# Decoder layer on one core: another order of the third probability transposes around the two key transposes

## The chip, the cores and the metric

The kernel runs on one core of a Trainium2 chip. The metric is the device time of one execution in microseconds (us). A core has five engines that matter here, each with its own instruction stream: PE (TensorE, the matmul engine, with its weight loads listed apart as PEld), DVE (VectorE), ACT (ScalarE), POOL (GpSimd) and SP (SyncE, which issues the DMAs). They wait for one another by semaphores.

## The reference

One pre-norm decoder layer on 32 sequences of 128 tokens and width 512, in fp32:

```python
x = x + attn(layernorm(x))                  # 16 heads of 32, rotary, causal
x = x + xattn(layernorm(x), ctx, pos)       # 32 heads of 16, axial rotary, keys from a context of width 256
x = x + ffn(layernorm(x))                   # 1408 hidden, silu gate, weights quantized to integers
```

The part in question is the softmax attention: scores, exponentials, and the product of the probabilities with the values. For that product the probabilities (queries by keys) have to be transposed, and for the scores the rotated queries and keys have to be transposed too. All these transposes are matmuls against an identity matrix on PE, from SBUF into a bank of PSUM, from which another engine copies the result back to SBUF.

## The kernel before, in words

The first phase (`attention_phase`) works through the 32 sequences one after another; the second (`ffn_phase`) does the feed-forward part in blocks of four sequences. In the first phase each engine runs a function `turn` with the numbers of several sequences at once: `sq` is the sequence whose self-attention is done, `cq` the one before it, whose cross-attention is done, and `nx` the one after, whose projections are made. Five turns are written out and 27 are a loop over `c`; in 30 turns both `sq` and `cq` are there. The order on each engine is written by hand, line by line, and nothing reorders it.

In each of these turns three sets of scores are turned into probabilities: "1" (self-attention), "2a" and "2b" (the two halves of the cross-attention heads). Each set fills the four PSUM banks `S[0]` to `S[3]`; DVE takes the row maxima, ACT the exponentials into `prob`, PE transposes `prob` back into the same banks, and DVE (banks 0 and 2, `even_copies`, L1215) and ACT (banks 1 and 3, `odd_copies`, L1025) copy them to `probT`. Then the next set of scores may be written into the banks (`collect`, a wait for these copies).

A transpose of a 128-row tile is done in two halves of 64 rows, and two tiles are done at a time: the first halves take rows 0 to 63 of one tile and rows 64 to 127 of the other, the second halves take the remaining rows of each (`swap`). Eight transposes make such a group of halves. Between the first and the second halves of a pair stands a semaphore (`halves_d`): the second halves wait until the first ones have been written (`first_halves_end`; the wait is at L564 to L565 for probabilities and at L589 to L590 for two other tiles). In the loop the wait's value is a register, so a small register instruction stands ahead of each.

The place that the change touches is `transpose_keys_and_probs`, at the end of a turn. There the rotated keys `k2` (into bank `TC`) and `k1` (into bank `PA`) are transposed as one pair, together with the third set, "2b", which is two pairs: banks 0 and 1, and banks 2 and 3. I call the groups K1 and K2 (first and second halves of the keys), A1 and A2 (of banks 0 and 1) and B1 and B2 (of banks 2 and 3). The order before is K1, A1, K2, B1, A2, B2. Ahead of it PE does `attend2("2a")` (L654, values times probabilities); behind it come three matmuls of the value projection (L672), the transposes of `z2` (L498), and at the start of the next turn `collect("2b")` and `scores1` (L522 and L527).

What is waited for around it: K1 waits for the rotated keys from POOL (`rope_sum`, L399), A1 and B1 for the exponentials of their banks. K2 releases `k1` to ACT (copy to `kT1`, L1072) and `k2` to DVE (copy to `RA["k2"]`, L1415). Behind these copies, in program order, stand ACT's and DVE's copies of the banks of "2b". POOL makes the key pairs (L421) from DVE's copy.

Of the kernel before, what the change touches and what calls it, by code (L numbers as in the profile page):

```python
# [138 lines left out]
def attention_phase(nc, fp32, fp32r, ALU, ACT, AX, x, ctx_in, pos, consts,  # L139
                    wq1, wk1, wv1, wo1, wq2, wkv2, wo2, bout, x2_dram, shared_f, shared, ident, mhalf_c, ffn):  # L140
    es = ExitStack()
    with es:
# [131 lines left out]
        def is_first(q):  # L274

            return isinstance(q, int) and q == 0

        def kind(u):

            return int(u[0])  # L280

        def nth(u, q):

            return q if u == "1" else 2 * q + (u == "2b")
# [210 lines left out]
        def _(pe):  # L495
# [48 lines left out]
            def first_halves_end(last):  # L544

                last.then_inc(halves_d, 1)
                crossed["n"] += 1
                return crossed["base"] + crossed["n"]

            def halves_of_probs(u, pair, swap):  # L550
                for i in range(G):
                    for half, rows in enumerate(HALVES):
                        c = 2 * pair + (half ^ swap)
                        last = nc.tensor.transpose(S[c][:, i * P + rows.start:i * P + rows.stop],  # L554
                                                   prob[rows, c, i, :], ident[rows, rows])
                return last

            def first_halves_of_probs(u, q, pair):
                pe.wait_ge(p_r[kind(u)], G * nth(u, q) + 2 * pair + 2)
                pe.sem_inc(gate, 1)  # L560
                return first_halves_end(halves_of_probs(u, pair, 0))

            def second_halves_of_probs(u, pair, ready):
                pe.wait_ge(halves_d, ready)  # L564
                pe.sem_inc(gate, 1)  # L565
                halves_of_probs(u, pair, 1).then_inc(pT_d[kind(u)], 2)
# [16 lines left out]
            def first_halves_of_two(tiles):  # L583
                pe.sem_inc(gate, 1)
                return first_halves_end(halves_of_two(tiles, 0)[1])

            def second_halves_of_two(tiles, ready):

                pe.wait_ge(halves_d, ready)  # L589
                pe.sem_inc(gate, 1)  # L590
                second, first = halves_of_two(tiles, 1)
                return first, second

            def transpose_keys_and_probs(sq, cq, nx):
                keys = ((TC, RA["k2"]), (PA, RA["k1"]))
                pe.wait_ge(rot["k2"], sq + 1)
                if is_first(sq):
                    pe.wait_ge(riT_r[1], 1)
                pe.wait_ge(rot["k1"], nx + 1)
                keys_ready = first_halves_of_two(keys)  # L600
                if cq is not None:
                    ready = [first_halves_of_probs("2b", cq, 0)]
                k2, k1 = second_halves_of_two(keys, keys_ready)
                k2.then_inc(rT_d["k2"], 1)
                k1.then_inc(rT_d["k1"], 1)
                if cq is not None:
                    ready.append(first_halves_of_probs("2b", cq, 1))
                    for pair in range(2):
                        second_halves_of_probs("2b", pair, ready[pair])

            def transpose_query_z1_and_probs(sq, cq, nx, oq):
                tiles = ((PA, RA["q2"]), (PC, z1))
# [98 lines left out]
            def turn(sq, cq, nx, nz, oq):  # L711
# [90 lines left out]
                if has_s:  # L802
                    transpose_keys_and_probs(sq, cq, nx)
# [1025 lines left out]
```

## Time and profile before

| | |
|---|---|
| median of 3 runs | 1657.49 us (1656.73 to 1662.46) |
| the profiled execution, its own time | 1660.14 us |
| its span, first to last instruction | 1658.4 us |
| PE busy | 1612.2 us, 97% of the span |
| DVE busy | 1161.4 us, 70% |
| ACT busy | 967.2 us, 58% |
| POOL busy | 548.9 us, 33% |
| mean granted clock of PE | 0.992 |

The span is one execution seen by the profiler; 1.7 us of that execution lie around it. PE is far ahead of the other engines, in both phases. The profile's length of a single matmul is from its start to the end of its result; matmuls overlap, so that the time a group costs is read from the start of one group to the start of the next.

### The profile page before, as it was taken

The numbers are of one execution on the slowest core, as the hardware profiler recorded it, in microseconds if no ns is written. First come the engines' busy times: TensorE is split into PE (matmuls) and PEld (weight loads), VectorE is DVE, ScalarE is ACT, GpSimd is POOL, SyncE is SP. The second block draws the span as 40 slices with busy tenths as digits, with TensorE's granted clock in tenths as the row PEclk, the third lists the DMA queues.
The fourth block names the chain that finished last, engine by engine and source line by source line (L and its number), as shares of the span: only waits on it lengthen the run. The fifth ranks groups of instructions, "written<-read, shape, count | busy, mean of one in ns | idle before, by whom it ended". The sixth has DMA issues, their size and how long they took to land. (4 is left out here: it accounts for less than half of the span.)

```text
span 1658.4 us, 42381 instructions
## 1 busy us (share of the span) xinstructions
PE 1612.2 (97%) x15332; PEld 1262.7 (76%) x15332; DVE 1161.4 (70%) x2087; ACT 967.2 (58%) x3876; POOL 548.9 (33%) x535
## 2 busy tenths in 40 slices
PE   6899999999999999999999999988999999999997
PEld 4677777777777777777777777766888888888885
DVE  7788888888888888888888888786644344444332
ACT  6477777777777776777777776774422222222221
POOL 4344443444444443444444444431011011011011
PEclk9899999999999999999999999998999999999999
DMA  6011111111110101111111111024221021120110
GB/s 218 29 32 32 37 30 55 30 30 37 47 38 30 37 30 55 30 30 37 43 42 30 37 30 40 17 72 149 93 77 50 27 76 33 43 76 25 51 51 26
DMA packets 55098, 81.00 MB, mean 49 GB/s; under 512 B 4880, under 2 KB 25488, under 8 KB 55056
## 3 DMA queue, kind: packets, MB, share of 16 engines
q1 hardware_dynamic: 55056, 80.43, 15.1%
q8 instruction: 28, 0.46, 0.1%
q14 instruction: 14, 0.11, 0.0%
HBM read 63.63 MB, written 16.78 MB: 48 GB/s over the span
## 5 line engine op out<-in xcount | busy, mean ns | idle before, releaser
L957 ACT ACTIVATE prob<-bank,nmax 128x128 f32<-128x128 f32 x1536 | 540.2, 406 | 146.3 <-DVE nmax L1209 142.5
L957 ACT ACTIVATION_READ_ACCUMULATOR prob<-bank,nmax 128x1 f32 x1536 | 377.1, 246 | 0.0
L1621 PE MATMUL fbank<-shared,piece_hi 128*128 128x512 f32 x1152 | 280.3, 394 | 0.0
L1209 DVE TENSOR_REDUCE nmax<-bank 128x4 f32<-128x512 f32 x376 | 233.5, 682 | 51.5 <-PE bank L537 42.7
L1621 PEld LDWEIGHTS fbank<-shared,piece_hi 128*128 128x128 f32 x1152 | 215.8, 187 | 53.2
L399 POOL TENSOR_TENSOR rope_buf<-rope_buf 128x512 f32<-128x512 f32 x128 | 165.7, 1304 | 128.1 <-DVE rope_buf L1162 128.0
L1773 DVE SCALAR_TENSOR_TENSOR h<-fbank,su_c,sil 128x512 f32<-128x512 f32 x88 | 65.9, 749 | 200.7 <-PE fbank L1621 197.2
L1707 ACT ACTIVATE sil<-fbank,sg_c 128x512 f32<-128x512 f32 x88 | 60.5, 688 | 175.4 <-PE fbank L1621 172.3
L1713 ACT ACTIVATE h_h<-h 128x512 fp32r<-128x512 f32 x88 | 55.6, 632 | 175.2 <-DVE h L1773 175.2
L449 POOL TENSOR_TENSOR cn_l<-cn,cn_h 128x512 fp32r<-128x512 f32 x64 | 82.8, 1294 | 204.0 <-DVE cn L1201 204.0
L513 PE MATMUL bank<-shared,z1T_h 128*128 128x512 f32 x520 | 141.4, 413 | 4.4 <-ACT shared L940 2.6
L554 PE MATMUL bank<-ident,prob 64*128 64x64 f32 x2976 | 135.8, 226 | 1.4 <-ACT prob L957 1.4
L1604 POOL TENSOR_TENSOR xr<-xr,ys 128x512 f32<-128x512 f32 x32 | 40.2, 1290 | 288.9 <-DVE ys L1793 288.9
L1215 DVE COPY probT<-bank 128x512 f32<-128x512 f32 x186 | 119.1, 682 | 23.7 <-PE bank L554 23.7
L554 PEld LDWEIGHTS bank<-ident,prob 64*128 64x128 f32 x2976 | 115.6, 139 | 25.1 <-issue 24.4
L1025 ACT ACTIVATE probT<-bank 128x512 f32<-128x512 f32 x186 | 101.3, 600 | 46.1 <-PE bank L554 46.1
L513 PEld LDWEIGHTS bank<-shared,z1T_h 128*128 128x128 f32 x520 | 94.1, 191 | 40.2 <-issue 18.7
L1636 PE MATMUL fbank<-piece_hi,h_h 128*128 128x512 f32 x288 | 115.2, 400 | 0.5 <-DVE h_l L1776 0.5
L1636 PE MATMUL fbank<-piece_hi,h_l 128*128 128x512 f32 x288 | 113.7, 395 | 0.0
L1776 DVE TENSOR_TENSOR h_l<-h,h_h 128x512 fp32r<-128x512 f32 x88 | 62.9, 714 | 61.5 <-ACT h_h L1713 61.5
L421 POOL TENSOR_TENSOR kT<-rope_buf,cst 128x512 f32<-128x512 f32 x62 | 63.2, 1041 | 67.2 <-DVE rope_buf L1415 67.2
L537 PE MATMUL bank<-kT,qT 32*128 32x256 f32 x1024 | 77.6, 406 | 6.0 <-DVE probT L1261 2.0
(181 smaller groups left out, 3167.8 us busy)
## 6 DMA issues: line engine op xcount, KB each, us to landing
xA<-in_x SPq DMA_DIRECT2D x32, 256.0 KB, 3.2
xB<-in_x SPq DMA_DIRECT2D x32, 256.0 KB, 3.1
x_scratch<-x SPq DMA_DIRECT2D x32, 256.0 KB, 2.0
shared_loaded<-x_scratch SPq DMA_DIRECT2D x8, 1024.0 KB, 7.7
xr<-x_scratch SPq DMA_DIRECT2D x8, 1024.0 KB, 5.6
out<-xr SPq DMA_DIRECT2D x8, 1024.0 KB, 4.3
cx<-in_ctx SPq DMA_DIRECT2D x32, 128.0 KB, 2.2
range_window<-in_wg SPq DMA_DIRECT2D x27, 112.0 KB, 2.0
```

What stands on the lines that cost most here:

```text
L399: pool.tensor_tensor(RA[n][:, :], RA[n][:, :], RB[n][:, :], ALU.add).then_inc(rot[n], 1)
L449: pool.tensor_tensor(cn_l[:, :, :], cn[:, :, :], cn_h[:, :, :], ALU.subtract).then_inc(cn_lo[n], 1)
L513: last = nc.tensor.matmul(dst[:, :], a[:, j, :], w[:, j, cols], start=(n == 0), stop=(n == 3 * k - 1))
L537: last = nc.tensor.matmul(S[g][:, 2 * P * i:2 * P * (i + 1)], qT2[rows, j, :], kT2[rows, j, :, :].rearrange("p e t -> p (e t)"), start=Tru ...
L554: last = nc.tensor.transpose(S[c][:, i * P + rows.start:i * P + rows.stop], prob[rows, c, i, :], ident[rows, rows])
L957: last = nc.scalar.activation(prob[:, c, i, :], S[c][:, i * P:(i + 1) * P], ACT.Exp, bias=nmax[:, c, i:i + 1], accum_out=rs[:, h:h + 1])
L1025: nc.scalar.activation(probT[:, c, :, :].rearrange("p g t -> p (g t)"), S[c][:, :], ACT.Copy).then_inc(pTo_r[kind(u)], 1)
L1209: nc.vector.tensor_reduce(out=nmax[:, c, :], in_=S[c][:, :].rearrange("p (g k) -> p g k", g=G), op=ALU.max, axis=AX, negate=True).then_inc ...
L1215: nc.vector.tensor_copy(probT[:, c, :, :].rearrange("p g t -> p (g t)"), S[c][:, :]).then_inc(pTe_r[kind(u)], 1)
L1621: last = nc.tensor.matmul(dst[:, :], w[:, k, cols], z[:, k, :], start=(n == 0), stop=(n == len(passes) * KT - 1))
L1636: last = nc.tensor.matmul(DN[s][:, :], a[j % 2][:, tok], w[piece][:, j % 2, :], start=(j == 0 and n == 0), stop=(j == HT - 1 and n == len( ...
L1773: nc.vector.scalar_tensor_tensor(out=h[j % 2][:, :], in0=UP[j % 2][:, :], scalar=su_c[:, j:j + 1], in1=sil[j % 2][:, :], op0=ALU.mult, op1 ...
```

## The change

`transpose_keys_and_probs` gets the order A1, K1, A2, K2, B1, B2: the first halves of banks 0 and 1 stand ahead of the wait for the keys, their second halves between the first and second halves of the keys, and the first and second halves of banks 2 and 3 directly behind one another. No instruction is added or taken away, and no other engine's program changes.

```diff
                 keys = ((TC, RA["k2"]), (PA, RA["k1"]))
+                if cq is not None:
+                    ready = [first_halves_of_probs("2b", cq, 0)]
                 pe.wait_ge(rot["k2"], sq + 1)
                 if is_first(sq):
                     pe.wait_ge(riT_r[1], 1)
                 pe.wait_ge(rot["k1"], nx + 1)
                 keys_ready = first_halves_of_two(keys)
                 if cq is not None:
-                    ready = [first_halves_of_probs("2b", cq, 0)]
+                    second_halves_of_probs("2b", 0, ready[0])
                 k2, k1 = second_halves_of_two(keys, keys_ready)
                 k2.then_inc(rT_d["k2"], 1)
                 k1.then_inc(rT_d["k1"], 1)
                 if cq is not None:
                     ready.append(first_halves_of_probs("2b", cq, 1))
-                    for pair in range(2):
-                        second_halves_of_probs("2b", pair, ready[pair])
+                    second_halves_of_probs("2b", 1, ready[1])
```

On PE, in the loop's turn, from the end of `attend2` to the value projection, before (a row of 8 matmuls is one group; L579 are the keys, L554 the probabilities; the rows ISA and REGISTER_ALU work out the value of the wait that follows, at L559 of a first half of probabilities, at L564 of a second half, at L589 of the keys' second halves):

```order
L654 MATMUL bank<-probT,v2o 32x128 x4
L579 MATMUL bank<-ident,rope_buf 128x64 x8
L559 ISA
L554 MATMUL bank<-ident,prob 128x64 x8
L589 REGISTER_ALU
L579 MATMUL bank<-ident,rope_buf 128x64 x8
L559 REGISTER_ALU
L554 MATMUL bank<-ident,prob 128x64 x8
L564 REGISTER_ALU
L554 MATMUL bank<-ident,prob 128x64 x8
L564 REGISTER_ALU
L554 MATMUL bank<-ident,prob 128x64 x8
```

The same place after the change:

```order
L655 MATMUL bank<-probT,v2o 32x128 x4
L559 ISA
L554 MATMUL bank<-ident,prob 128x64 x8
L579 MATMUL bank<-ident,rope_buf 128x64 x8
L564 REGISTER_ALU
L554 MATMUL bank<-ident,prob 128x64 x8
L589 REGISTER_ALU
L579 MATMUL bank<-ident,rope_buf 128x64 x8
L559 REGISTER_ALU
L554 MATMUL bank<-ident,prob 128x64 x8
L564 REGISTER_ALU
L554 MATMUL bank<-ident,prob 128x64 x8
```

The keys' second halves move from third to fourth place, the second halves of banks 0 and 1 from fifth to third, and between the last two groups, B1 and B2, no other group is left.

On DVE, in the same turn, what follows these transposes, with the waits, after the change (before, every line number is lower by one):

```order
L1136 TENSOR_SCALAR z<-x1A,mv,nt 128x512 [waits z2T_done,vector_small_step]
L1416 COPY rope_buf<-bank 128x512 [waits k2_transposed]
L1215 ISA
L1216 COPY probT<-bank 128x512 [waits prob2T_done]
L1215 REGISTER_ALU
L1216 COPY probT<-bank 128x512 [waits prob2T_done]
```

Nothing moved here: the copy of the keys still stands ahead of the copies of banks 0 and 2.

## Rows read from the trace of the kernel before

**Rows 1.** The page: busy time, share of the span and instructions of each engine.
```profile
PE 1612.2 (97%) x15332; PEld 1262.7 (76%) x15332; DVE 1161.4 (70%) x2087; ACT 967.2 (58%) x3876; POOL 548.9 (33%) x535
```

**Rows 2.** Busy times by stretch: columns named in the first row; 25 turns.
```profile
core 0: us, PE busy (x) PEld busy (x) DVE busy (x) ACT busy (x) POOL busy (x), PEclk, DMA share, GB/s
190.70:1040.20 849.50, 849.00 (x10304) 656.36 (x10300) 709.88 (x1301) 627.85 (x2853) 385.48 (x375) 1.00 0.12 36
```

**Rows 3.** PE timeline, one turn (start us, us, what), from attend2 to next scores.
```profile
632.10 0.40 PE L654 MATMUL bank<-probT,v2o 128*32 128x128 f32 x8
632.43 0.46 PE L579 MATMUL bank<-ident,rope_buf 64*128 64x64 f32 x8
632.73 0.41 PE L554 MATMUL bank<-ident,prob 64*128 64x64 f32 x8
633.05 0.46 PE L579 MATMUL bank<-ident,rope_buf 64*128 64x64 f32 x8
633.32 0.44 PE L554 MATMUL bank<-ident,prob 64*128 64x64 f32 x8
633.57 0.44 PE L554 MATMUL bank<-ident,prob 64*128 64x64 f32 x8
633.91 0.46 PE L554 MATMUL bank<-ident,prob 64*128 64x64 f32 x8
634.30 0.97 PE L672 MATMUL bank<-shared,z1T_l 128*128 128x512 f32 x3
635.11 0.60 PE L498 MATMUL bank<-ident,z 128*128 128x128 f32 x4
635.72 0.44 PE L522 MATMUL bank<-causal,ident_b 32*32 32x512 bf16 x16
```

**Rows 4.** DVE timeline, same turn, behind the key transposes.
```profile
633.55 0.69 DVE L1415 COPY rope_buf<-bank 128x512 f32<-128x512 f32 x1 [0.80 <-PE bank L579]
634.16 1.28 DVE L1215 COPY probT<-bank 128x512 f32<-128x512 f32 x2
```

**Rows 5.** PE timeline, last turn with both sequences, behind the loop.
```profile
1042.90 0.60 PE L498 MATMUL bank<-ident,z 128*128 128x128 f32 x4
1043.43 0.43 PE L522 MATMUL bank<-causal,ident_b 32*32 32x512 bf16 x16
```

**Rows 6.** ACT timeline, the turn of rows 3: exponentials' ends, copies.
```profile
629.85 0.24 ACT L957 ACTIVATION_READ_ACCUMULATOR prob<-bank,nmax 128x1 f32 x1
...
632.60 0.29 ACT L957 ACTIVATION_READ_ACCUMULATOR prob<-bank,nmax 128x1 f32 x1
633.52 0.60 ACT L1072 ACTIVATE kT<-bank 128x512 f32<-128x512 f32 x1 [0.63 <-PE bank L579]
634.05 1.09 ACT L1025 ACTIVATE probT<-bank 128x512 f32<-128x512 f32 x2
```

**Rows 7.** How often: line L590 (second halves of two tiles), line L723 (loop turns).
```profile
L590 PEldq EVENT_SEMAPHORE  x61: 51/51/51, 52.5 to 1074.6; - x61
...
L723 PEldq ALU_OP  x27: 36/36/39, 125.4 to 1009.3; - x27
```

**Rows 8.** POOL timeline, the keys' rotary sums, in the turn of rows 3.
```profile
629.62 2.53 POOL L399 TENSOR_TENSOR rope_buf<-rope_buf 128x512 f32<-128x512 f32 x2 [2.56 <-DVE rope_buf L1162]
```

**Rows 9.** POOL and PE timelines, the first turn that has both sequences.
```profile
85.82 2.54 POOL L399 TENSOR_TENSOR rope_buf<-rope_buf 128x512 f32<-128x512 f32 x2 [2.44 <-DVE rope_buf L1162]
...
88.19 0.40 PE L654 MATMUL bank<-probT,v2o 128*32 128x128 f32 x8
88.53 0.46 PE L579 MATMUL bank<-ident,rope_buf 64*128 64x64 f32 x8
```

**Rows 10.** Busy times by stretch, end of the attention phase (columns of rows 2).
```profile
1109.00:1119.00 10.00, 7.99 (x83) 6.17 (x83) 7.81 (x15) 8.72 (x42) 1.86 (x2) 1.00 0.01 2
1119.60:1129.80 10.20, 9.08 (x61) 6.69 (x58) 7.37 (x15) 6.19 (x35) 1.27 (x1) 0.50 0.01 2
```

## Prediction

> **What bounds the kernel now.** I read the page's busy times first: PE is busy for 97% of the span, DVE for 70% [rows 1]. Then the busy times by stretch: in 25 turns PE is busy for 849.00 of 849.50 us at a granted clock of 1.00, its upper level of 2.4 GHz [rows 2]. A turn takes 849.50 / 25 = 33.98 us. So whatever lengthens PE's own sequence in a turn lengthens the kernel, and "busy" hides small pauses, since a matmul's length runs to the end of its result. These pauses I read from the starts in PE's timeline of one turn [rows 3]; last come the timelines of the engines that PE releases or waits for there [rows 4, 6, 8].
>
> In rows 3 the six groups of eight transposes start at 632.43 (K1), 632.73 (A1), 633.05 (K2), 633.32 (B1), 633.57 (A2) and 633.91 (B2), and the value projection at 634.30. Four things are to be seen.
>
> - A group that waits for nothing takes 633.57 - 633.32 = 0.25 us to the start of the next.
> - K2 may start only when K1 has been written. K1 ends at 632.43 + 0.46 = 632.89, K2 starts at 633.05: a hand-over of 0.16 us behind the end. A1 lies in that gap and does not fill it: A1 to K2 takes 0.32 us, not 0.25.
> - B2 waits for B1 in the same way: B1 ends at 633.32 + 0.44 = 633.76, B2 starts at 633.91, 0.15 us later. A2 lies in that gap: A2 to B2 takes 0.34 us.
> - A2 waits for A1 and pays nothing: two groups lie between.
>
> So a pair with one group between its halves pays about 0.1 us, a pair with two groups none. The old order pays twice.
>
> **The change part by part.** Nothing is added or removed; the sum is what the new order pays.
>
> *Entry.* A1 now stands first. It needs the exponentials of bank 1, which end at 629.85 + 0.24 = 630.09 [rows 6], 2.3 us early. K1 stands second and needs POOL's second key sum, ready at 629.62 + 2.53 = 632.15 [rows 8]; K1 would start at 632.73. No cost, and no gain: the step from the last row of attend2 to the first transpose is 632.43 - 632.10 = 0.33 us here, with POOL done 0.28 us before it, and 88.53 - 88.19 = 0.34 us in the first turn, where POOL ends at 85.82 + 2.54 = 88.36, 0.17 us before it [rows 3, 8, 9]. POOL comes 0.11 us later there and the step is the same, so POOL does not set it; it belongs to the change from one form of matmul to another, which stays.
>
> *A2 in third place.* A1 starts at 632.43 and ends at 632.89, like K1 before. A2 waits for it as K2 did: start 633.05. Same pause as before.
>
> *K2 in fourth place.* K1 starts at 632.73 and ends 0.41 later, at 633.14; plus 0.16 it is 633.30. A2's matmuls reach to 633.05 + 0.27 = 633.32 (the step of a group behind a wait, 633.32 - 633.05). K2 starts at 633.32, no pause. It ends at 633.32 + 0.44 = 633.76; before it ended at 633.05 + 0.46 = 633.51. **The keys come 0.25 us later.**
>
> *B1 and B2.* B1 starts at 633.57 and ends at 634.01. B2 needs it and has nothing between: start 634.01 + 0.15 = 634.16, against 633.91. The projection follows 0.39 us behind B2's start, as in rows 3: 634.55 against 634.30. **PE loses 0.25 us a turn**, one group's worth of cover.
>
> *What the keys release.* In the loop, scores1 starts at 635.72, 0.61 us behind the start of the z2 transposes; in the turn behind the loop it is 1043.43 - 1042.90 = 0.53 us [rows 3, 5]. In the loop the later arrival is DVE's copy of bank 2: it ends at 634.16 + 1.28 = 635.44, 0.28 us ahead of scores1 [rows 4]. That chain begins with K2 (DVE's key copy at 633.55 stands ahead of the bank copies), so it moves by 0.25 us too, to 635.69, and scores1 to 635.97. Both paths to scores1 move by the same 0.25 us; the larger counts, not the sum. That banks 0 and 1 are transposed 0.5 us earlier (A2 from 633.57 to 633.05) is worth nothing, since DVE and ACT copy them only behind the key copies. B2's end, 634.16 + 0.46 = 634.62, is in time for the second copies: DVE's would start near 634.16 + 0.64 + 0.25 = 635.05, ACT's near 634.05 + 0.55 + 0.25 = 634.85 [rows 4, 6]. B1 needs the last exponentials at 632.60 + 0.29 = 632.89 [rows 6], in time either way. POOL's key pairs, DMAs and queues follow these copies and move with them.
>
> *Sum.* L590 is passed 61 times, 31 times by the keys and 30 times by the other pair; the key transposes have a third set beside them in 30 turns (27 of them in the loop [rows 7], three written out). 30 x 0.25 = 7.5 us. Against the profiled execution: 1660.14 + 7.5 = 1667.6 us. That execution stands 2.65 us above the median of the runs, 1657.49, so my forecast is 1657.49 + 7.5 = **1665.0 us**, 0.45% more. A difference of 0.5% (8.3 us, 0.28 us a turn) is about what a measurement of this kernel can tell from no change.
>
> *The one price that no row shows* is a hand-over with nothing between. From below I take a pause shortened to nothing: 0 us. From above, the rows' hand-over of 0.15 us plus one more semaphore instruction of 0.05 us [rows 7] and the slower opening seen at K1 (632.73 - 632.43 = 0.30 us to the next group against 0.27): 0.08 more, 0.33 us a turn, 9.9 us in all. I take 0.15 us, which two hand-overs in the same turn agree on.
>
> A group is worth 0.25 us here, 0.031 us a transpose [rows 3]. The Trainium skill ("TensorE: Matmul & The Clock Gate", section "Back-to-back issue gap") gives an issue floor of about 25 ns for a moving size up to 64. By that eight transposes would be 0.20 us and the sum, as an estimate from that page, 6.0 us; the row is a quarter above the page, and the row decides.
>
> **The rivals.**
>
> *The bare hand-over costs more (slower).* With B2 directly behind B1 the array runs empty, and B2 opens as slowly as K1 does behind attend2. Price as above, up to 9.9 us: 1667.4 us. It decides once the hand-over is over 0.03 us longer than the 0.15 us in rows 3. For it: nothing lies in the pause to keep the array filled. Against it: in rows 3 both hand-overs measure the same though different groups stand in them.
>
> *The clock falls (slower).* At the end of attention, where PE was busy for 7.99 of 10 us, the granted clock fell from 1.00 to 0.50 (1.2 GHz) for 10.2 us [rows 10]. One such stretch costs about 5.1 us; one more would give 1670 us. Against it: the turns already hold two pauses each and stand at 1.00 [rows 2]. The Trainium skill ("TensorE: Matmul & The Clock Gate", section "A second HAM failure mode: psum-queue depth-cycling") says that frequent small idle times between groups of matmuls can make the clock swing; in the turns of this trace they do not.
>
> *The early banks pay back part.* If the bank copies were released by A2 rather than by the keys, scores1 would lose its lag of 0.61 - 0.53 = 0.08 us in the 27 loop turns: -2.2 us, 1662.8 us. Against it: the key copy is ahead of them on DVE, and it is later now.
>
> *POOL sets the entry after all.* Then A1 would start up to 0.11 us earlier (the amount by which POOL differs between the two turns): -3.3 us, 1661.7 us. Against it: the equal steps in rows 3 and 9.
>
> That the change does nothing is out: the order shows it.
>
> **How the numbers follow.** Forecast 0.55, bare hand-over dearer 0.28, clock 0.05, early banks 0.07, entry 0.05. Slower by over 0.5% are the second and third and, as the forecast lies only 0.8 us under that bound and runs differ by some us, a little of the first: 0.37. Faster by over 0.5% has no mechanism; 0.02 for the unseen. The rest, 0.61, is within 0.5%. The range goes from just under the entry's case, 1660.5, to somewhat above the dear hand-over, 1669.5.
>
> **What would show it.** In the new profile: K2's successor, DVE's key copy, 0.25 us later against the entry; two rows of eight matmuls at L554 at the end with 0.59 us from start to start instead of 0.34; scores1 still 0.28 us behind the end of DVE's bank copies; a turn of 34.23 us instead of 33.98. It is wrong if the B1 to B2 step is off 0.59 by more than 0.03, if the turn grows by another amount than that step, or if the clock in the turns leaves 1.00.

## The result, and the profile after

The changed kernel took 1665.65 us (median of 7 runs, 1662.43 to 1668.39), the kernel before 1657.49 us (7 runs, 1655.17 to 1662.46). The ratio, which is taken over the runs and is not the quotient of the two medians (they differ by 8.2 us), is 1.0044, 95% interval 1.0032 to 1.0056: slower by 0.44%. That is less than the 0.5% that I had taken for the least that can be told from no change; the interval, 0.12% to either side, tells it from none.

The page's busy times of the changed kernel, in the columns of [rows 1]:

```profile
span 1666.6 us, 42381 instructions
PE 1615.3 (97%) x15332; PEld 1263.0 (76%) x15332; DVE 1161.8 (70%) x2087; ACT 965.2 (58%) x3876; POOL 548.4 (33%) x535
```

The span is 8.2 us longer than the 1658.4 before, with the same instructions; no engine's share moved. The place is seen in PE's timeline of one turn (start us, us, what), which answers to [rows 3]:

```profile
636.11 0.40 PE L655 MATMUL bank<-probT,v2o 128*32 128x128 f32 x8
636.44 0.46 PE L554 MATMUL bank<-ident,prob 64*128 64x64 f32 x8
636.74 0.42 PE L579 MATMUL bank<-ident,rope_buf 64*128 64x64 f32 x8
637.06 0.46 PE L554 MATMUL bank<-ident,prob 64*128 64x64 f32 x8
637.33 0.44 PE L579 MATMUL bank<-ident,rope_buf 64*128 64x64 f32 x8
637.58 0.44 PE L554 MATMUL bank<-ident,prob 64*128 64x64 f32 x8
638.17 0.46 PE L554 MATMUL bank<-ident,prob 64*128 64x64 f32 x8
638.56 0.97 PE L673 MATMUL bank<-shared,z1T_l 128*128 128x512 f32 x3
639.37 0.60 PE L498 MATMUL bank<-ident,z 128*128 128x128 f32 x4
639.98 0.44 PE L522 MATMUL bank<-causal,ident_b 32*32 32x512 bf16 x16
```

The six rows of eight are A1, K1, A2, K2, B1, B2. The first five stand 0.30, 0.32, 0.27 and 0.25 us apart, as five groups did before, whatever is in them. From B1 to B2 it is 638.17 - 637.58 = 0.59 us, where the last step before was 0.34. From the entry (the start of the first group) to the projection it is 638.56 - 636.44 = 2.12 us against 1.87, and to scores1 3.54 against 3.29.

DVE's timeline of the same turn, which answers to [rows 4]:

```profile
637.81 0.69 DVE L1416 COPY rope_buf<-bank 128x512 f32<-128x512 f32 x1 [1.04 <-PE bank L579]
638.42 1.28 DVE L1216 COPY probT<-bank 128x512 f32<-128x512 f32 x2
```

The key copy starts 637.81 - 636.44 = 1.37 us behind the entry, before 1.12; DVE's idle time ahead of it grew from 0.80 to 1.04 us. The bank copies end at 639.70, and scores1 is again 0.28 us behind them.

The busy-time view of 24 turns (columns of [rows 2]), and then the start of scores1 at its two ends in PE's timeline:

```profile
195.00:1017.00 822.00, 817.97 (x9909) 630.50 (x9912) 681.63 (x1249) 601.54 (x2737) 370.39 (x361) 1.00 0.12 37
```
```profile
195.05 0.44 PE L522 MATMUL bank<-causal,ident_b 32*32 32x512 bf16 x16
...
1016.49 0.44 PE L522 MATMUL bank<-causal,ident_b 32*32 32x512 bf16 x16
```

The same two starts in the trace before:

```profile
193.95 0.44 PE L522 MATMUL bank<-causal,ident_b 32*32 32x512 bf16 x16
...
1009.55 0.44 PE L522 MATMUL bank<-causal,ident_b 32*32 32x512 bf16 x16
```

A turn takes (1016.49 - 195.05) / 24 = 34.227 us, before (1009.55 - 193.95) / 24 = 33.983 us. The difference is 0.243 us, from the unrounded starts. PE's idle time in this stretch rose to 4.0 us of 822, about 0.17 us a turn, where before it was 0.5 of 849.5 [rows 2]: the new pause outlasts the modelled end of the matmul ahead of it and so shows as idle. The granted clock is 1.00, the upper level. Of the span's 8.2 us the 24 turns hold 24 x 0.243 = 5.8; what is ahead of them 1.1, the two behind them 0.5, and all that follows, where nothing was changed, 0.8. The 1.1 us are uneven: of four changed turns in there one is 0.48 us shorter than before, and the first of the loop is 0.85 us longer, 0.59 of it by a longer idle time of PE far from the changed place (0.76 us against 0.17).

### The profile page after: what moved, and what is told of

Read it like the earlier page. It is cut to its first block and busy times, and to the rows that moved or that the text cites. A ratio compares the mean times of both kernels' runs of the same rounds, so it can differ in the third digit from the quotient of the medians.

```text
span 1666.6 us, 42381 instructions
## 1 busy us (share of the span) xinstructions
PE 1615.3 (97%) x15332; PEld 1263.0 (76%) x15332; DVE 1161.8 (70%) x2087; ACT 965.2 (58%) x3876; POOL 548.4 (33%) x535
## 5 line engine op out<-in xcount | busy, mean ns | idle before, releaser
L554 PE MATMUL bank<-ident,prob 64*128 64x64 f32 x2976 | 147.4, 229 | 5.8 <-ACT prob L958 1.3
L554 PEld LDWEIGHTS bank<-ident,prob 64*128 64x128 f32 x2976 | 119.4, 139 | 38.8 <-issue 38.0
```

## The experiments

The question was which of two things costs the time, since both moved by the same 0.25 us: PE's own pause between B1 and B2, or the later K2, on which DVE's and ACT's copies hang. Diffs are against the kernel before, except where the text names another; times are medians, compared with runs of the kernel before on the same chip in the same session (1658.57 us, for three bare pairs and the second attempt 1658.23, for the third attempt 1659.17). Some runs also replace the list `ready` by two names, which alters no order; two of the diffs leave that out. The length of a turn is taken between the same two starts of scores1 as above. "Entry" is the start of the first of the six groups, and the value before is in brackets.

### One pair bare, the keys where they were

```diff
-                    ready = [first_halves_of_probs("2b", cq, 0)]
+                    ready_a = first_halves_of_probs("2b", cq, 0)
                 k2, k1 = second_halves_of_two(keys, keys_ready)
...
-                    ready.append(first_halves_of_probs("2b", cq, 1))
-                    for pair in range(2):
-                        second_halves_of_probs("2b", pair, ready[pair])
+                    second_halves_of_probs("2b", 0, ready_a)
+                    ready_b = first_halves_of_probs("2b", cq, 1)
+                    second_halves_of_probs("2b", 1, ready_b)
```

> Order K1, A1, K2, A2, B1, B2: the keys stay where they were, only B1 and B2 lose what stood between them. Theory of the cover (the change costs PE the group that stood between B1 and B2): the step from B1 to B2 is 0.59 us as in the changed kernel, the projection 0.25 us later than before; DVE's chain does not move, so in the loop scores1 first uses up the 0.08 us by which PE was ahead of DVE's copy: 27 x 0.17 + 3 x 0.25 = 5.3 us over the kernel before, about 1662.8 us. Rival of the late keys (the change costs because K2 and with it DVE's key copy and bank copies come 0.25 us later, and PE would have had the time): no change, 1657.5 us, scores1 still 0.28 us behind DVE's last bank copy.

Measured: 1665.46 us, ratio 1.0036 (1.0022 to 1.0049), by the ratio 6.0 us over the kernel before. PE's timeline of a turn, then DVE's last copies:

```profile
634.07 0.46 PE L579 MATMUL bank<-ident,rope_buf 64*128 64x64 f32 x8
...
634.68 0.46 PE L579 MATMUL bank<-ident,rope_buf 64*128 64x64 f32 x8
634.96 0.69 PE L554 MATMUL bank<-ident,prob 64*128 64x64 f32 x16
635.80 0.46 PE L554 MATMUL bank<-ident,prob 64*128 64x64 f32 x8
...
637.00 0.60 PE L498 MATMUL bank<-ident,z 128*128 128x128 f32 x4
637.53 0.43 PE L522 MATMUL bank<-causal,ident_b 32*32 32x512 bf16 x16
```
```profile
635.19 0.69 DVE L1415 COPY rope_buf<-bank 128x512 f32<-128x512 f32 x1 [0.79 <-PE bank L579]
635.79 1.28 DVE L1215 COPY probT<-bank 128x512 f32<-128x512 f32 x2
```

A2 and B1 stand in one row of 16 that starts at 634.96; with 0.25 for A2, B1 starts at 635.21 and B2 0.59 us later. DVE's key copy is 1.12 us behind the entry, as before. Its last bank copy ends at 637.07, now 0.46 us ahead of scores1; scores1 stands 0.53 us behind the z2 transposes, so PE's own sequence sets it. From the entry to scores1 it is 3.46 us (3.29): 0.17 more, as the theory of the cover has it. The turn is 34.128 us, 0.145 longer than before: some 0.02 us of the 0.17 come back elsewhere in the turn. The rival of the late keys alone falls: the keys were not late and the kernel is slower.

### No pause at all

```diff
-                    ready = [first_halves_of_probs("2b", cq, 0)]
+                    ready_a = first_halves_of_probs("2b", cq, 0)
+                    ready_b = first_halves_of_probs("2b", cq, 1)
                 k2, k1 = second_halves_of_two(keys, keys_ready)
...
-                    ready.append(first_halves_of_probs("2b", cq, 1))
-                    for pair in range(2):
-                        second_halves_of_probs("2b", pair, ready[pair])
+                    second_halves_of_probs("2b", 0, ready_a)
+                    second_halves_of_probs("2b", 1, ready_b)
```

> Order K1, A1, B1, K2, A2, B2: two groups stand between the halves of every pair, so no second half should wait. Theory that only PE's pauses count: both pauses of the kernel before go, 0.22 us a turn, 30 x 0.22 = 6.6 us faster, 1650.9 us. Theory of two paths (scores1 follows the later one of PE's own sequence and DVE's chain from K2): PE gains 0.22 us up to the projection, but K2 ends 0.15 us later (fourth place, no pause ahead of it), DVE's copies with it, and scores1 stands 0.15 us later behind DVE's copy of bank 2: 30 x 0.15 = 4.5 us slower, 1662.0 us.

Measured: 1665.22 us, ratio 1.0040 (1.0026 to 1.0053), 6.6 us slower. PE's timeline, then DVE's and ACT's:

```profile
634.42 0.46 PE L579 MATMUL bank<-ident,rope_buf 64*128 64x64 f32 x8
634.71 0.76 PE L554 MATMUL bank<-ident,prob 64*128 64x64 f32 x16
635.28 0.44 PE L579 MATMUL bank<-ident,rope_buf 64*128 64x64 f32 x8
635.53 0.69 PE L554 MATMUL bank<-ident,prob 64*128 64x64 f32 x16
636.15 0.96 PE L672 MATMUL bank<-shared,z1T_l 128*128 128x512 f32 x3
636.96 0.60 PE L498 MATMUL bank<-ident,z 128*128 128x128 f32 x4
637.94 0.44 PE L522 MATMUL bank<-causal,ident_b 32*32 32x512 bf16 x16 [0.38 <-DVE probT L1215]
```
```profile
635.76 0.69 DVE L1415 COPY rope_buf<-bank 128x512 f32<-128x512 f32 x1 [1.02 <-PE bank L579]
636.37 1.28 DVE L1215 COPY probT<-bank 128x512 f32<-128x512 f32 x2
```
```profile
634.57 0.30 ACT L957 ACTIVATION_READ_ACCUMULATOR prob<-bank,nmax 128x1 f32 x1
```

PE reaches the projection 1.73 us behind the entry (1.87), and then gives it all back: scores1 is 0.98 us behind the z2 transposes (0.61), with 0.38 us of idle time put down to DVE's bank copy, and 3.52 us behind the entry (3.29). The turn is 34.186 us, 0.20 longer than before. So the second path is real, and by itself is enough to lose the time. It lost more than I expected, 0.23 us against 0.15, since K2 stands 0.86 us behind the entry, 0.24 later than before. Of the 0.09 that I had missed, the three groups ahead of K2 explain 0.03 (0.30 + 0.25 + 0.25 = 0.80, where I had 0.77), and most of the rest lies in a step of 0.30 us from A1 to B1. The last exponentials end at 634.87, 0.14 us ahead of B1's start at 635.01, so B1 probably waited for them; no run tests that.

### Every pair bare

```diff
-                if cq is not None:
-                    ready = [first_halves_of_probs("2b", cq, 0)]
                 k2, k1 = second_halves_of_two(keys, keys_ready)
...
-                    ready.append(first_halves_of_probs("2b", cq, 1))
-                    for pair in range(2):
-                        second_halves_of_probs("2b", pair, ready[pair])
+                    ready_a = first_halves_of_probs("2b", cq, 0)
+                    second_halves_of_probs("2b", 0, ready_a)
+                    ready_b = first_halves_of_probs("2b", cq, 1)
+                    second_halves_of_probs("2b", 1, ready_b)
```

> Order K1, K2, A1, A2, B1, B2: nothing stands between the halves of any pair, so the suspected cost is paid three times. Theory of the cover: each second half starts 0.15 us behind the end of its first half, a step of 0.59 to 0.62 us instead of 0.25; the projection starts 0.85 us later against the entry than before. K2 ends where it did, DVE's copy of bank 2 waits for B2 but is not the later of the two, so scores1 is 0.77 us later in the loop: 27 x 0.77 + 3 x 0.85 = 23.3 us over the kernel before, about 1681.9 us. Rival of the late keys: no change. If a bare hand-over were dearer when it is repeated, or lowered the granted clock in the turns (which the cover theory leaves at 1.00), the turn would grow by more than 0.85 us.

Measured: 1681.93 us, ratio 1.0145 (1.0130 to 1.0161), 24 us slower. PE's timeline of a turn, then the busy times of the stretch of [rows 2]:

```profile
643.53 0.46 PE L579 MATMUL bank<-ident,rope_buf 64*128 64x64 f32 x8
644.15 0.47 PE L579 MATMUL bank<-ident,rope_buf 64*128 64x64 f32 x8 [0.15 <-PE bank L579]
644.42 0.45 PE L554 MATMUL bank<-ident,prob 64*128 64x64 f32 x8
645.03 0.71 PE L554 MATMUL bank<-ident,prob 64*128 64x64 f32 x16
645.89 0.46 PE L554 MATMUL bank<-ident,prob 64*128 64x64 f32 x8
```
```profile
190.70:1040.20 849.50, 838.19 (x10128) 643.83 (x10129) 697.66 (x1268) 616.68 (x2784) 378.51 (x368) 1.00 0.12 36
```

K1 ends at 643.99 and K2 starts at 644.15; A1 ends at 644.87 and A2 starts at 645.03: 0.16 us each time, and for the keys the profile puts the idle 0.15 us down to PE's own write. The steps are 0.62, 0.61 and (645.89 less 645.03 and A2's 0.27) 0.59 us. The turn is 34.755 us, 0.77 longer than before, as expected. The cost goes with the number of bare pairs, one hand-over is as long as another, and the clock stays at 1.00.

### The change, with bank 0 copied ahead of the keys on DVE

The order on PE is that of the changed kernel, and the diff is against it.

```diff
-            def even_copies(u, q):
-                for c in (0, 2):
+            def even_copies(u, q, banks=(0, 2)):
+                for c in banks:
...
+                if has_c:
+                    even_copies("2b", cq, (0,))
                 if has_s:
                     dve.wait_ge(rT_d["k2"], sq + 1)
                     nc.vector.tensor_copy(RA["k2"][:, :], TC[:, :]).then_inc(k2T_c, 1)
                 if has_c:
-                    even_copies("2b", cq)
+                    even_copies("2b", cq, (2,))
```

> The changed kernel's order on PE (A1, K1, A2, K2, B1, B2), and on DVE the copy of bank 0 ahead of the key copy, so that DVE can use that banks 0 and 1 are transposed early. Theory of two paths: PE's step from B1 to B2 stays 0.59 us, but DVE's last bank copy ends where it did before the change, so that PE alone sets scores1: 0.17 us a loop turn over the kernel before, 27 x 0.17 + 3 x 0.25 = 5.3 us, 1662.8 us, which is 2.2 us less than the changed kernel. Rival of the late keys alone: all of the change's cost goes, 1657.5 us. Rival of PE's pause alone, without DVE: as the changed kernel, 1665 us.

Measured: 1663.45 us, ratio 1.0030 (1.0019 to 1.0041), by the ratio 5.0 us slower than the kernel before. DVE's timeline, and the last two steps of PE's:

```profile
636.55 0.69 DVE L1216 COPY probT<-bank 128x512 f32<-128x512 f32 x1 [0.80 <-PE bank L554]
637.16 0.68 DVE L1418 COPY rope_buf<-bank 128x512 f32<-128x512 f32 x1
637.76 0.68 DVE L1216 COPY probT<-bank 128x512 f32<-128x512 f32 x1
```
```profile
638.36 0.60 PE L498 MATMUL bank<-ident,z 128*128 128x128 f32 x4
638.88 0.43 PE L522 MATMUL bank<-causal,ident_b 32*32 32x512 bf16 x16
```

DVE's idle time is back to 0.80 us, its last copy ends at 638.44, 0.44 us ahead of scores1, and scores1 follows PE's z2 transposes by 0.52 us. The turn is 34.106 us: 0.12 less than the changed kernel's, 0.12 more than before. The rival of the late keys alone falls again, since the cost did not go. That DVE's order gained something against the changed kernel is shown by the turn only; the intervals of the two ratios overlap. So the early transposes of banks 0 and 1 can be used, but only as far as DVE was the later path; PE's pause stays.

### Attempts to beat the kernel before

The first keeps the order and moves one projection matmul from ahead of the six groups to behind them:

```diff
-            V1_SPLIT = 9
+            V1_SPLIT = 8
```

> The order of the kernel before, but one of the value projection's matmuls (0.24 us) moved from ahead of the key transposes to behind them (8 ahead, 4 behind, instead of 9 and 3). Theory of two paths: K2 and DVE's chain come 0.24 us earlier against PE's own sequence, so that scores1 no longer waits for DVE's copy in the loop: 27 x 0.08 = 2.2 us faster than the kernel before, 1655.3 us, with scores1 0.53 us behind the z2 transposes as in the turn behind the loop. The key sums of POOL are then ready only 0.04 us ahead of the first group, so up to 0.05 us a turn may be lost there. Theory that only PE's pauses count: no change, 1657.5 us.

Measured: 1658.70 us, ratio 1.0001 (0.9991 to 1.0010). The turn is 33.936 us, 0.05 shorter, with scores1 0.53 us behind z2 as expected. POOL's timeline and PE's:

```profile
630.17 2.53 POOL L399 TENSOR_TENSOR rope_buf<-rope_buf 128x512 f32<-128x512 f32 x2 [2.55 <-DVE rope_buf L1162]
```
```profile
632.41 0.40 PE L654 MATMUL bank<-probT,v2o 128*32 128x128 f32 x8
632.80 0.46 PE L579 MATMUL bank<-ident,rope_buf 64*128 64x64 f32 x8
```

POOL's key sum ends at 632.70, 0.10 us ahead of K1, and the step into K1 is 0.39 us (0.33): 0.06 us are lost there, a little more than the 0.05 that I had allowed. What is left, about 27 x 0.05 = 1.3 us, is below what the times can tell.

The second puts A1 first, so that the entry does not wait for POOL, K2 between B1 and B2 as their cover, and bank 0 first on DVE (the `V1_SPLIT` and `even_copies` edits above, and):

```diff
+                if cq is not None:
+                    ready_a = first_halves_of_probs("2b", cq, 0)
                 pe.wait_ge(rot["k2"], sq + 1)
...
-                    ready = [first_halves_of_probs("2b", cq, 0)]
+                    second_halves_of_probs("2b", 0, ready_a)
+                    ready_b = first_halves_of_probs("2b", cq, 1)
                 k2, k1 = second_halves_of_two(keys, keys_ready)
...
-                    ready.append(first_halves_of_probs("2b", cq, 1))
-                    for pair in range(2):
-                        second_halves_of_probs("2b", pair, ready[pair])
+                    second_halves_of_probs("2b", 1, ready_b)
```

> An attempt to beat the kernel before: order A1, K1, A2, B1, K2, B2 on PE (K2 is the cover between B1 and B2), DVE's copy of bank 0 ahead of the key copy, and 8 and 4 instead of 9 and 3 value projection matmuls around it. Theory of two paths: PE pays the same two pauses as before (A1 to A2 and B1 to B2 with one group between), A1 at the entry does not wait for POOL's key sums, DVE's chain ends 0.24 us earlier against PE and no longer sets scores1: a loop turn is 0.08 to 0.10 us shorter, 27 x 0.09 = 2.4 us faster, about 0.15%, near what five rounds can tell. Rival of the late keys: K2 ends 0.25 us later against the projection than in the changed kernel, so slower than that, above 1665 us.

Measured: 1658.84 us, ratio 1.0003 (0.9993 to 1.0013): no gain, and the expected one missed; the turn is 33.970 us. The rival of the late keys, above 1665 us, falls. ACT's timeline of a turn, DVE's last copy, and PE's last two steps:

```profile
633.51 0.60 ACT L1073 ACTIVATE kT<-bank 128x512 f32<-128x512 f32 x1 [0.90 <-PE bank L579]
634.01 1.08 ACT L1026 ACTIVATE probT<-bank 128x512 f32<-128x512 f32 x2
```
```profile
634.25 0.68 DVE L1216 COPY probT<-bank 128x512 f32<-128x512 f32 x1
```
```profile
634.84 0.60 PE L498 MATMUL bank<-ident,z 128*128 128x128 f32 x4
635.44 0.44 PE L522 MATMUL bank<-causal,ident_b 32*32 32x512 bf16 x16
```

Scores1 is 0.60 us behind z2 again. DVE's last copy ends at 634.93 here; ACT's at 635.09, 0.35 us ahead of scores1. I had moved K2 later and looked only at DVE; ACT's key copy hangs on the same group. The third attempt tests that by giving ACT the same order as DVE:

```diff
-            def odd_copies(u, q):
-                for c in (1, 3):
+            def odd_copies(u, q, banks=(1, 3)):
+                for c in banks:
...
+                if has_c:
+                    odd_copies("2b", cq, (1,))
                 if has_n:
                     act.wait_ge(rT_d["k1"], nx + 1)
...
                 if has_c:
-                    odd_copies("2b", cq)
+                    odd_copies("2b", cq, (3,))
```

> The previous attempt (order A1, K1, A2, B1, K2, B2, DVE's copy of bank 0 ahead of the key copy, 8 and 4 value projection matmuls), with ACT's copy of bank 1 ahead of its key copy as well. In that attempt ACT's key copy came later with K2 and its copy of bank 3, ending 0.35 us ahead of scores1, had become the last to arrive. Theory of the later path, now with three chains (PE, DVE, ACT): ACT's bank 1 copy fits between A2 and K2, its last copy ends about 0.5 us earlier, scores1 follows PE's own sequence at 0.53 us behind the z2 transposes, and a loop turn takes 33.89 us against 33.98: 27 x 0.09 = 2.4 us less than the kernel before, ratio 0.9985. If ACT was not the cause, the turn stays at 33.97 us and the time equal to the kernel before.

Measured: 1656.16 us against 1659.17, ratio 0.9989 (0.9976 to 1.0001). PE's last two steps:

```profile
635.37 0.60 PE L498 MATMUL bank<-ident,z 128*128 128x128 f32 x4
635.90 0.43 PE L522 MATMUL bank<-causal,ident_b 32*32 32x512 bf16 x16
```

Scores1 is 0.53 us behind z2, and the turn is 33.867 us, 0.103 shorter than in the second attempt, from which only ACT's order differs: ACT's chain was the cause. Against the kernel before the turn is 0.117 shorter, which is 3.2 us over 27 turns. The measured times agree in direction and size, but their interval just takes in no change, so that this version is faster by its trace and not yet shown to be by its times.

## Why the prediction was right

- **What bounds the kernel.** PE's sequence in the turn, and at its end the chain from K2 over DVE to scores1, with a clock of 1.00 in the turns. The turn grew by 0.243 us where I had 0.25, and PE's busy share hid it, as it hid the two pauses before. That whatever lengthens PE's own sequence lengthens the kernel was too strong as I put it: with one pair bare, PE's sequence up to the projection grew by 0.25 us and the turn by 0.145.
- **The entry.** No cost and no gain: the step from attend2 is 636.44 - 636.11 = 0.33 us, as in [rows 3]. The first group no longer waits for POOL here, and the step is the same, so POOL did not set it. In the first attempt, where POOL ends only 0.10 us ahead of K1, the step is 0.39.
- **A2 in third place, K2 in fourth.** Steps of 0.32 and 0.27, as worked out; K2 ended 0.25 us later and DVE's key copy with it.
- **B1 and B2.** The one price that no row showed. B1 ends at 637.58 + 0.44 = 638.02 and B2 starts at 638.17: 0.15 us, the value taken, with nothing between. The projection follows B2 by 0.39 us, as before, so B2 does not open more slowly either. The run with three bare pairs repeats the hand-over, which takes the rival of a dearer one with it. What the 0.15 us consist of, no run separates.
- **Two paths to scores1.** Both moved by 0.25 us, and the larger counted. With the keys left early the loss to scores1 is 0.17 us, with DVE's order mended 0.16; with PE's pauses all gone it is 0.23. The turns grew by 0.145, 0.12 and 0.20 us. Either path alone makes the turn longer. The rival of the early banks had its mechanism, but not in this change: only once DVE's order lets it does the turn get shorter, by 0.12 us, where I had priced it at 0.08.
- **The sum.** 30 x 0.25 = 7.5 us, 0.45%; measured 0.44%, interval 0.32 to 0.56%. In the profiles 7.4 of 8.2 us lie in the attention phase up to its last full turn, but some of that agreement is luck, since the turns ahead of the 24 differ by amounts of -0.48 to 0.85 us that are not mine. The 0.8 us behind it belong to no step of mine and their cause is open. That the medians came within 0.7 us of the forecast is luck too, as the runs of one kernel lie up to 7 us apart; the turn is what bears the sum out.
- **The clock.** It did not fall in the turns, neither here nor with three bare pairs, where 0.15 us of idle time three times a turn left the granted clock at 1.00. The oscillation that the Trainium skill ("TensorE: Matmul & The Clock Gate", section "A second HAM failure mode: psum-queue depth-cycling") describes for frequent small idle times did not come at pauses of this size. The 5.1 us that I had set for a stretch of 10.2 us at half clock was at the upper end: see the last section.
- **The page's price of a group.** By the Trainium skill's floor ("TensorE: Matmul & The Clock Gate", section "Back-to-back issue gap") the lost cover would have been, as an estimate from that page, 0.20 us a turn. The step from B1 to B2 grew by 0.25 us, so the row was the better price.

The miss was in an experiment: in the second attempt I left out ACT, which the prediction itself had followed.

## What to carry to other kernels

Where a second step on an engine waits for a first step of the same engine, look at what stands between them: it is worth as much as it covers. Here a group of 0.25 us taken out of a gap that it had not filled cost its whole length, and a gap with two groups in it cost nothing. An earlier result is worth nothing until the engine that consumes it also takes it earlier, so follow each released engine's queue, all of them, down to where they meet again. When two paths meet with nearly equal arrival, test each alone: mending one shows only the small lead of the other.

## What the runs showed that I had not expected

The runs of one kernel spread by some 7 us, almost as much as the effect, and the spread goes with the mean granted clock of a run. In the runs of the kernel before with the median of 1658.57 us, the slowest had a span of 1661.8 us at a clock of 0.990, and the fastest spans, 1655.2 to 1656.6 us, stood at 0.994 and 0.995. In the profile before, the clock stood at 0.50 for 10.2 us at the end of the attention phase [rows 10]; in the last attempt's profile (columns of [rows 2]) it did not fall there at all:

```profile
1090.00:1120.00 30.00, 24.38 (x240) 18.22 (x238) 24.37 (x52) 23.31 (x105) 8.08 (x9) 1.00 0.00 1
1120.00:1150.00 30.00, 23.91 (x180) 19.00 (x178) 20.52 (x32) 14.21 (x44) 4.76 (x4) 1.00 0.39 119
```

From the last start of scores1 to the end of the span it was 581.1 us in the kernel before and 578.2 us in this one. The other profiles agree: 577.3 to 578.2 us in the three without a fall there (three bare pairs, the second and third attempts), 581.1 to 582.9 us in the five where the clock was at 0.50 for 10 us or more, and 579.7 us in the one with a shorter fall (bank 0 copied ahead of the keys). By these profiles, whose programs differ only in the turns, a fall of 10.2 us costs some 3 to 5 us. So small changes are better read from the length of a turn, which over the 24 turns of one profile varies by less than a tenth of a microsecond, than from a few total times. What decides whether the clock falls there stays open.
